# New engine orders, PSUM banks and buffers between the two mixtures of a two-layer recurrent kernel

**Trace summary.** The page is one execution under the profiler, slowest core; times in us unless marked ns, Lnnn a source line. Parts: engine busy times, 40 slices in busy tenths (PEclk is TensorE's granted clock), DMA queues, the critical chain, the costliest instruction groups (busy, mean ns, idle before and its releaser), DMA issues. The chain is left out here.

```text
span 1201.7 us, 18211 instructions
## 1 busy us (share of the span) xinstructions
PE 1008.9 (84%) x5032; PEld 418.2 (35%) x5032; DVE 870.2 (72%) x1795; ACT 768.9 (64%) x1460; POOL 609.1 (51%) x632
## 2 busy tenths in 40 slices
PE   4699999999898999778998989989999874888870
PEld 3123232333333322133443443434344332454440
DVE  4698889898989898845777676767676553555554
ACT  1066666667676777666776767767777533777751
POOL 5422323332332312356678869686878630355555
PEclk9999999999999999989999999999999976999995
DMA  2462825131331402789998989896879424122126
GB/s 62 75 133 64 200 73 107 38 58 41 53 66 27 75 11 60 185 221 206 223 170 209 184 200 186 195 220 161 216 157 192 101 103 148 46 65 75 59 79 241
DMA packets 118757, 149.72 MB, mean 125 GB/s; under 512 B 18217, under 2 KB 72089, under 8 KB 118223
## 3 DMA queue, kind: packets, MB, share of 16 engines
q1 hardware_dynamic: 111854, 139.65, 50.2%
q0 software_dynamic: 6272, 8.94, 2.4%
q10 hardware_dynamic: 544, 0.13, 0.2%
HBM read 109.44 MB, written 40.04 MB: 124 GB/s over the span
## 5 line engine op out<-in xcount | busy, mean ns | idle before, releaser
L762 ACT ACTIVATE a_probs<-a_score 128x512 f32<-128x512 f32 x512 | 293.1, 597 | 126.7 <-PE a_score L843 120.1
L940 DVE TENSOR_REDUCE a_mx<-a_mxps 128x2 f32<-128x1024 f32 x256 | 306.0, 1213 | 38.1 <-PE a_mxps L834 37.5
L1539 POOL TENSOR_TENSOR m_hidl<-m_hid,m_hidh 128x512 f16<-128x512 f32 x222 | 258.0, 1176 | 98.3 <-ACT m_hidh L1602 92.7
L1811 DVE TENSOR_TENSOR m_hid<-m_h,p_gates 128x512 f32<-128x512 f32 x215 | 146.3, 686 | 73.4 <-ACT m_h L1608 53.2
L1608 ACT ACTIVATE m_h<-m_h 128x512 f32<-128x512 f32 (+1 forms) x264 | 153.5, 582 | 36.6 <-PE m_h L1716 33.7
L1602 ACT ACTIVATE m_hidh<-m_hid 128x512 f16<-128x512 f32 x222 | 137.7, 620 | 53.6 <-DVE m_hid L1811 39.1
L855 PE MATMUL a_ops<-a_probs,a_vst 128*32 128x512 f32 x1024 | 136.4, 605 | 0.8 <-ACT a_probs L762 0.8
L1694 PE MATMUL m_y<-m_hidh,p_wdh 128*128 128x512 f16 (+1 forms) x264 | 100.6, 381 | 27.6 <-POOL m_hidl L1539 25.9
L2103 POOL DMA_INDIRECT t_picked<-e_yrow,p_rows x77 | 76.1, 988 | 89.5 <-DVE e_yrow L2236 67.4
L2247 DVE SCALAR_TENSOR_TENSOR e_hidl<-e_h,e_hidh 128x468 f16<-128x468 f32 (+1 forms) x96 | 57.9, 603 | 73.9 <-ACT e_hidh L2119 45.6
L843 PE MATMUL a_score<-a_qstack,a_kstack 128*128 128x512 f16 x256 | 96.9, 384 | 8.6 <-ACT a_probs L762 7.0
(11 more groups left out here) (263 smaller groups left out, 1882.9 us busy)
## 6 DMA issues: line engine op xcount, KB each, us to landing
p_gates<-t_cw SPq DMA_DIRECT2D x256, 256.0 KB
t_slots<-p_blank SPq DMA_DIRECT2D x8, 723.9 KB
p_rows<-t_slots SPq DMA_DIRECT2D x7, 723.9 KB
t_qparts<-a_qparts SPq DMA_DIRECT2D x32, 128.0 KB
t_picked<-p_blank SPq DMA_DIRECT2D x8, 512.0 KB
p_raw<-up SPq DMA_DIRECT2D x8, 512.0 KB, 5.5
p_raw<-down SPq DMA_DIRECT2D x8, 512.0 KB, 6.3
a_xin<-x SPq DMA_DIRECT2D x8, 256.0 KB, 3.7
```

The costliest lines, as they stand in the source:

```text
L762: act.activation(probs[:, kt % 2, g, :], score[:, g % 2, :], ACT.Exp, scale=SCALE / (QS * QS)).then_inc(exp_done, 1)
L940: dve.tensor_reduce(mx[ahead % 2][:, j // 2, g:g + 2], mxps[:, j % 2, :, :], AX.X, ALU.max).then_inc(mx_done, 1)
L1539: pool.tensor_tensor(hidl[0:r0, k % r, :], hid[0:r0, k % r, :], hidh[0:r0, k % r, :], ALU.subtract).then_inc(lo_done[0], 1)
L1811: dve.tensor_tensor(gated, h, gates[:, q % (SLOTS * GROUP), :], ALU.mult).then_inc(mul_done, 1)
```

**Starting point.**

| what | value |
|---|---|
| time, median of 3 runs | 1192.91 us (1192.29 to 1193.06) |
| the profiled execution's own time | 1204.18 us |
| its span | 1201.7 us |
| mean granted TensorE clock | 0.966 of full |
| TensorE, matmuls busy | 1008.9 us (84%) |
| VectorE busy | 870.2 us (72%) |
| ScalarE busy | 768.9 us (64%) |
| GpSimd busy | 609.1 us (51%) |

**Task.**

```python
x = x + s * g                          # layer 0: attention times gated mixture
xn = _layernorm(x, axis=-1)
# s = _L1_attn_ref(xn, W, b, ln_w, ln_b):
gates = jnp.einsum('bsd,gd->bsg', x, W) + b
f, i, o, z_raw = jnp.split(gates, 4, axis=-1)
f, i, o, z = sigmoid(f), sigmoid(i), sigmoid(o), tanh(z_raw)
def step(c, fioz_t):
    c = f_t * c + i_t * z_t
    h = o_t * jnp.tanh(_layer_norm(c, ln_w, ln_b))
    return (c, h)
# g = _silu(_L1_ffn_ref(xn, router_w, w1, w2)): 8 experts, top 2, capacity 1281
logits = xf @ router_w.T
...
rank = cumulative count of the tokens of each expert, up to this one
buf = zeros.at[flat_e, slot].add(xf[token_id])
h = silu(einsum('ech,ehf->ecf', buf, w1)); out_buf = einsum('ecf,efh->ech', h, w2)
x = x + s * g
```

**Modification.** The lists of the engines' orders behind the last unit are new, GpSimd has a list of its own (`POOL_END`) in place of its loop, and the PSUM banks of these steps are assigned anew. In the new lists TensorE has the gates of batch 7 before cT of batch 6 and nT of batch 5, and VectorE has the normalization and s1 of batch 4 earlier. Batches 6 and 7 have their own SBUF buffers, laid over the rings of the units; the moments and deviations have four buffers in place of two. The counter of cn and s1 is split in two. The wait for the stores of s moves from the end of the mixture phase to the head of SyncE's part of the expert phase.

```diff
-PE_END = ((4, "f"), (7, "prodT"), (4, "i"), (4, "z"), (4, "o"), (7, "xnT"), (7, "logits"), (4, "cT"), (5, "f"), (5, "i"),
-          (7, "rank"), (5, "z"), (5, "o"), (4, "nT"), (5, "cT"), (4, "sR"), (6, "f"), (6, "i"), (6, "z"), (6, "o"),
-          (6, "cT"), (5, "nT"), (7, "f"), (7, "i"), (7, "z"), (7, "o"), (5, "sR"), (7, "cT"), (6, "nT"), (6, "sR"),
-          (7, "nT"), (7, "sR"))
...
+PE_END = ((4, "f"), (4, "i"), (7, "prodT"), (4, "z"), (4, "o"), (5, "f"), (5, "i"), (4, "cT"), (5, "z"), (7, "xnT"),
+    (5, "o"), (7, "logits"), (4, "nT"), (6, "f"), (6, "i"), (4, "sR"), (7, "rank"), (6, "z"), (5, "cT"), (6, "o"), (7,
+    "f"), (7, "i"), (7, "z"), (7, "o"), (6, "cT"), (5, "nT"), (5, "sR"), (7, "cT"), (6, "nT"), (7, "nT"), (6, "sR"),
+    (7, "sR"))
+ACT_END = ((7, "g"), (4, "f"), (4, "i"), (4, "z"), (4, "o"), (7, "x1"), (5, "f"), (5, "i"), (5, "z"), (7, "xnT"), (5,
+    "o"), (4, "nT"), (6, "f"), (7, "share"), (6, "i"), (4, "sR"), (6, "z"), (6, "o"), (7, "f"), (7, "i"), (7, "z"),
+    (7, "o"), (5, "nT"), (5, "sR"), (6, "nT"), (7, "nT"), (6, "sR"), (7, "sR"))
...
-           (4, "caggr"), (7, "top0"), (7, "top1"), (5, "lin_f"), (7, "share"), (7, "slots"), (4, "cnorm"), (5, "iz"),
-           (5, "scan"), (4, "s1"), (5, "cstats"), (5, "caggr"), (6, "lin_f"), (6, "iz"), (6, "scan"), (6, "cstats"),
-           (6, "caggr"), (5, "cnorm"), (7, "lin_f"), (7, "iz"), (7, "scan"), (5, "s1"), (7, "cstats"), (7, "caggr"),
-           (6, "cnorm"), (6, "s1"), (7, "cnorm"), (7, "s1"))
+    (4, "caggr"), (5, "lin_f"), (5, "iz"), (4, "cnorm"), (7, "top0"), (7, "top1"), (4, "s1"), (7, "share"), (5,
+    "scan"), (7, "slots"), (5, "cstats"), (5, "caggr"), (6, "lin_f"), (6, "iz"), (6, "scan"), (5, "cnorm"), (6,
+    "cstats"), (6, "caggr"), (5, "s1"), (7, "lin_f"), (7, "iz"), (7, "scan"), (7, "cstats"), (7, "caggr"), (6,
+    "cnorm"), (7, "cnorm"), (6, "s1"), (7, "s1"))
+POOL_END = ((7, "rstd"), (4, "crstd"), (7, "send"), (7, "send"), (5, "crstd"), (7, "send"), (7, "send"), (7, "send"),
+    (7, "send"), (7, "send"), (7, "send"), (6, "crstd"), (7, "crstd"))
...
+END_BANK = {(4, "f"): 5, (4, "i"): Y_BANK, (4, "z"): 5, (4, "o"): Y_BANK, (5, "f"): 4, (5, "i"): Y_BANK, (4, "cT"): 5,
+            (5, "z"): Y_BANK, (5, "o"): 3, (4, "nT"): 5, (6, "f"): 3, (6, "i"): 4, (4, "sR"): 5, (7, "rank"): "xnT",
+            (6, "z"): 4, (5, "cT"): Y_BANK, (6, "o"): 5, (7, "f"): "xnT", (7, "i"): 5, (7, "z"): 3, (7, "o"): 5, (6,
+            "cT"): 4, (5, "nT"): Y_BANK, (5, "sR"): Y_BANK, (7, "cT"): 3, (6, "nT"): 4, (7, "nT"): 3, (6, "sR"): 4,
+            (7, "sR"): 3}
...
     def early(self):
 
-        return self.index() < 2
+        return self.index() < 2 or self.index() >= BATCH - 2
+
+    def room(self):
+
+        return self.p + 2 * (self.index() >= BATCH - 2)
...
+        def buffers(name, late):
+            return [sb(f"{name}{p}", [P, TOK])[:] for p in range(2)] + late
+
+        def wide_part(t, k):
+            return t[:].rearrange("p r x -> p (r x)").bitcast(F32)[:, k * TOK:k * TOK + TOK]
...
-        tg = {g: [sb(f"tanh_{g}{p}", [P, TOK]) for p in range(2)] for g in "io"}
-        gate_f, cell, s1 = ([sb(f"{n}{p}", [P, TOK]) for p in range(2)] for n in ("gate_f", "cell", "s1"))
-        cn = [sb(f"cn{p}", [P, TILES, D]) for p in range(2)]
+        tg = {g: buffers("tanh_" + g, [hid[:, k, :], hid[:, k + 1, :]]) for g, k in (("i", 0), ("o", 2))}
+        gate_f = buffers("gate_f", [hid[:, 4, :], hid[:, 5, :]])
+        cell, s1, cn = (buffers(n, [wide_part(t, k) for t in (hidh, hidl)]) for k, n in enumerate(("cell", "s1", "cn")))
...
             for late in PUT_OFF[1:]:
                 store_s(stage_of(late))
-            for p in range(2):
-                sp.wait_ge(s_out[p], 16 * PASSES)
             sp.wait_ge(x_out, 16 * BATCH)
...
-            inverse_std(LAST)
-            inverse_cell_std(stage_of(PUT_OFF[0]))
-            for j in range(SENDS):
-                send(LAST, j)
-                if j == SENDS // 2 - 1:
-                    inverse_cell_std(stage_of(PUT_OFF[1]))
-            for late in PUT_OFF[2:]:
-                inverse_cell_std(stage_of(late))
+            places = iter(range(SENDS))
+            for b, name in POOL_END:
+                if name == "rstd":
+                    inverse_std(stage_of(b))
+                elif name == "crstd":
+                    inverse_cell_std(stage_of(b))
+                else:
+                    send(stage_of(b), next(places))
...
         @block.sync
         def _(sp):
+            for p in range(2):
+                sp.wait_ge(pre.s1_out[p], 16 * PASSES)
             kept_rows(sp, scratch, kept, kept_in)
```

More of the change, by code:

```diff
@@ L143, in __init__ @@
         self.gate_in = [sem(f"gate_in{k}") for k in range(SLOTS)]
+        self.s1_out = [sem(f"s1_out{p}") for p in range(2)]
         self.blank = sb("blank", [P, REC])
@@ L1135 @@
 XN_RING = len(PUT_OFF) + 1
-PE_END = ((4, "f"), (7, "prodT"), (4, "i"), (4, "z"), (4, "o"), (7, "xnT"), (7, "logits"), (4, "cT"), (5, "f"), (5, "i"),
-          (7, "rank"), (5, "z"), (5, "o"), (4, "nT"), (5, "cT"), (4, "sR"), (6, "f"), (6, "i"), (6, "z"), (6, "o"),
-          (6, "cT"), (5, "nT"), (7, "f"), (7, "i"), (7, "z"), (7, "o"), (5, "sR"), (7, "cT"), (6, "nT"), (6, "sR"),
-          (7, "nT"), (7, "sR"))
-ACT_END = ((7, "g"), (4, "f"), (4, "i"), (4, "z"), (4, "o"), (7, "x1"), (7, "xnT"), (5, "f"), (5, "i"), (7, "share"), (5, "z"),
-           (5, "o"), (4, "nT"), (4, "sR"), (6, "f"), (6, "i"), (6, "z"), (6, "o"), (5, "nT"), (7, "f"), (7, "i"),
-           (7, "z"), (7, "o"), (5, "sR"), (6, "nT"), (6, "sR"), (7, "nT"), (7, "sR"))
@@ L1150 @@
-Y_BANK = NBANKS + HBANKS[0]
[L1151 to L1155, removed]
+PE_END = ((4, "f"), (4, "i"), (7, "prodT"), (4, "z"), (4, "o"), (5, "f"), (5, "i"), (4, "cT"), (5, "z"), (7, "xnT"),
+    (5, "o"), (7, "logits"), (4, "nT"), (6, "f"), (6, "i"), (4, "sR"), (7, "rank"), (6, "z"), (5, "cT"), (6, "o"), (7,
+    "f"), (7, "i"), (7, "z"), (7, "o"), (6, "cT"), (5, "nT"), (5, "sR"), (7, "cT"), (6, "nT"), (7, "nT"), (6, "sR"),
+    (7, "sR"))
@@ L1185, in bank_plan @@
             continue
-        if key[1] in ROUTE:
+        if key[1] in ("prodT", "xnT"):
             use(key, turn % NBANKS)
@@ L1203 @@
        "st_in": (32, 0), "ep_in": (32, 0), "route_full": (len(ROUTE), 0), "gates_full": (len(GATES), 0),
-       "x_out": (16, 0), "cell": (3, 0), "moments": (2 * TILES, 0), "inverse": (2, 0), "c_rel": (2, 0), "dma": (16, 0),
+       "x_out": (16, 0), "cell": (3, 0), "sums": (2, 0), "moments": (2 * TILES, 0), "inverse": (2, 0), "dma": (16, 0),
        "tiles": (TILES, 0), "logits": (1, 0), "sent": (16 * SENDS, 0)}
@@ L1333, in mixture_phase @@
         stats, mv = sb("stats", [P, TILES, 6]), sb("mv", [P, TILES, 2])
-        cstats, cmv = ([sb(f"{n}{p}", [P, TILES, k]) for p in range(2)] for n, k in (("cstats", 6), ("cmv", 2)))
+        cstats, cmv = ([sb(f"{n}{p}", [P, TILES, k]) for p in range(4)] for n, k in (("cstats", 6), ("cmv", 2)))
         vareps, rstd = (sb(n, [P, TILES, 1]) for n in ("vareps", "rstd"))
-        cvareps, crstd = ([sb(f"{n}{p}", [P, TILES, 1]) for p in range(2)] for n in ("cvareps", "crstd"))
+        cvareps, crstd = ([sb(f"{n}{p}", [P, TILES, 1]) for p in range(4)] for n in ("cvareps", "crstd"))
         rec = [sb(f"rec{p}", [P, TILES, REC]) for p in range(2)]
@@ L1381, in mixture_phase @@
         lo_done = (sem("pool_lo_done"), sem("dve_lo_done"))
-        x_added, x_kept, gate_done = (sem(n) for n in ("x_added", "x_kept", "gate_done"))
+        x_kept, gate_done = sem("x_kept"), sem("gate_done")
         g_done, prod_done, x_out = sem("g_done"), sem("prod_done"), sem("x_out")
@@ L1386, in mixture_phase @@
         xnT_rel, sR_rel = sem("xnT_rel"), sem("sR_rel")
-        rank_rel, c_rel = sem("rank_rel"), sem("c_rel")
+        rank_rel, cn_rel, s1_rel = sem("rank_rel"), sem("cn_rel"), sem("s1_rel")
         lg_full = sem("lg_full")
@@ L1393, in mixture_phase @@
         c_moments, c_inverse = sem("c_moments"), sem("c_inverse")
-        bias_done, s_out = sem("bias_done"), [sem(f"s_out{p}") for p in range(2)]
+        bias_done, s_out = sem("bias_done"), pre.s1_out
         top, tgap_done, shared_out, counting = (sem(n) for n in ("top", "tgap", "shares", "counting"))
@@ L1430, in bank_free @@
             else:
-                eng.wait_ge(c_rel, old.n("c_rel", 1 + (use == "nT")))
+                eng.wait_ge(cn_rel if use == "cT" else s1_rel, old.n("once", 1))
         JOB_AT = {(0, 0, 0, 8): 0, (0, 0, 0, 16): 1, (0, 0, 0, 24): 2, (0, 0, 1, 12): 3, (0, 1, 0, 12): 4,
@@ L1563, in inverse_cell_std @@
                 pool.wait_ge(c_moments, b.n("moments", 2 * TILES))
-                pool.tensor_scalar(cvareps[b.p][:], cmv[b.p][:, :, 1:2], 4 * LN_EPS, None, ALU.add).then_inc(c_inverse, 1)
+                pool.tensor_scalar(cvareps[b.index() % 4][:], cmv[b.index() % 4][:, :, 1:2], 4 * LN_EPS, None, ALU.add).then_inc(c_inverse, 1)
                 pool.wait_ge(c_inverse, b.n("inverse", 1))
```

(48 more changed lines are left out.)

**Forecast.** List order was taken to bound the stretch before the experts, then GpSimd's scatters. Last copy 13 to 17 us earlier plus 1.5 for the moved wait gave 14.5 to 18.5; forecast 15.5 less, 1177.4 us, range 1173.5 to 1183.

**Effect.** Change in run time: -1.3%.

The changed kernel takes 1177.6 us (median of 4, 1177.18 to 1178.73) against 1192.99 us (median of 4, 1192.29 to 1193.57): ratio 0.9873, 95% interval 0.9856 to 0.989, 15.4 us less. The prediction said 1177.4 us.

What follows compares the result with a forecast made beforehand.

Steps and rivals of the forecast that it cites:

- The order of the lists bounds the stretch, no engine is near its limit: Last mixture matmul to first experts' matmul, layer 0: of 57.3 us TensorE busy 34.2, VectorE 31.3, ScalarE 18.0; list order bounds.
- Batch 7's gates stand behind cn of batch 5, then its recurrence runs alone: TensorE stands 2.91 us before batch 7's gates at 987.16; new lists put them ahead, ending near 973 to 980.
- The next limit is GpSimd, whose eight scatters end at 982 at the latest, with the inverse deviations (crstd) of batches 6 and 7 behind them: After the routing's slots at about 969 to 970, scatters of 1.27 us each hold up the last two normalizations.
- The last copy ends at about 990 to 994: End of the mixture's last row copy, in place of 1007.13: 13 to 17 us less.
- the sum: Earlier last copy plus moved wait: 14.5 to 18.5 us less; forecast 15.5 after a little off for missed engine hops.
- The moved wait: 1.5 us: Between last copy and experts' first transpose: takes away 1.8 of 2.85 us, less the store's issue, estimated 1.5 us.
- The experts' rows should be there: At the expert phase's start: rows are loaded soon after the scatters, and the phase moves forward unchanged.
- case for slower: TensorE drops to half clock early and shared banks chain four batches' gates, delaying routing: about 1196 us, chance 0.02.

**Why the prediction was right, and where it was right by luck.**

The main cause of the 15.4 us: every engine works through one fixed list, and in the old lists early steps stood behind steps of another chain. Batch 4's transpose cT and then its normalization each stood ready for 4.4 us behind the routing of batch 7, and all later recurrences behind them. The new lists let the recurrences go on sooner: in them these two steps start within 0.2 us of their data. From batch 4's scan to the experts' first transpose it took 54.7 us before and 38.4 us after. With the old lists and banks alone put back into the changed kernel, and its buffers and its moved wait kept, the time went back to 1190.91 us (kernel before beside it: 1192.6) and the stretch to 50.3 us. So the lists, with the banks that belong to them, made most of it: 11.9 of the 16.3 us of the stretch. Of the other 4.4 us, 1.9 are the moved wait; 2.5 arise around two gates of batch 6, which ran at the full clock in one trace (1.88 us) and at half in the other (3.62 us). As such a difference also came between runs of one and the same order, these 2.5 us are not put down to the buffers. How much of the 11.9 us the new banks made was not tried apart from the lists, and neither whether the new lists would run as fast with shared buffers.

- **"The order of the lists bounds the stretch, no engine is near its limit": right.** The engines other than TensorE are as busy as before, in 16.3 us less.
- **"Batch 7's gates stand behind cn of batch 5, then its recurrence runs alone": true as a sight, but it is the last link and not the first.** Its gates began at 968.21 in place of 987.16, but most of that was not theirs to gain: with the gates alone put behind cT of batch 6 and nT of batch 5 again (and batch 5's store out of the way) the stretch grew by 3.6 us, some 0.4 of it from another cause. With batch 4's normalization and product put back behind batch 7's routing it grew by 5.7 us. In the kernel before, cT of batch 4 was 4.5 us later, its normalization 9.1 us, batch 5's 12.3, batch 7's 18.2: each step that is held holds all that stand behind it. The two undone parts, both with the new banks, add up to 9.3 us of the 15.4 us between the stretch with the old lists (50.3) and the one of the new lists with the store out of the way (34.9). What the rest is made of, among the steps put forward in the lists (cT of batch 4 ahead of the routing's transpose and logits, batch 5's normalization ahead of batch 6's moments), and by how much the parts help each other, was not isolated.
- **"The next limit is GpSimd, whose eight scatters end at 982 at the latest, with the inverse deviations (crstd) of batches 6 and 7 behind them": the step that failed.** The scatters ended at 980.1, but batch 7's moments ended at 981.4, so its inverse deviation (begun at 981.5) could hardly have begun earlier. With batch 6's inverse deviation taken out from behind the last three scatters, the stretch was 35.0 us against 34.9. From its scan on, the limit is batch 7's own chain (transpose, moments, inverse deviation, normalization); the two limits fell within 0.1 us of each other, and that this step did not spoil the number was luck.
- **"The last copy ends at about 990 to 994": it ended at 992.5, for another reason.** The chain was quicker than forecast: its last transposes ended at 988.3, so the copy could have ended at 989. It stood 4.28 us, 3.5 of them after its transposes had ended, for the buffer that it shares with batch 5: the store of batch 5's rows, ready since 977.6, was issued only from 983.19, since SyncE's list had the wait for the scatters and the loads of the experts' rows (2.2 MB) ahead of it, and it landed at about 991.8. With that store issued first the stretch fell by 3.5 us, to 34.9 (median 1175.14 us). The diff did not touch this order; it came to matter since the recurrences had become quicker than what SyncE waits for. This term was missing from the sum, and the chain was over-estimated by 3 us against the middle of the forecast (989 for 992); that the two nearly cancelled was luck too.
- **"The moved wait: 1.5 us": right, a little low.** Put back, it was a wait of 1.8 us, and the gap from the last copy to the experts went from 0.97 to 2.84 us.
- **"The experts' rows should be there": right**, even when the expert phase began 3.5 us earlier still.
- **What the prediction's sum had no term for: TensorE's clock** (the clock stands there only in the time of batch 7's gates and in the case for slower). For the same work TensorE was busy 29.98 us before and 21.94 us after, at a granted clock of 0.69 and 0.80, a mixture of the two levels 1.2 and 2.4 GHz. With batch 7's gates put back behind the two steps, TensorE stood 3.48 us, then took 1.09 us for four transposes in place of 0.63, and 5.6 us for batch 7's gates in place of 4.0. So a held step can cost twice, by the wait and by the slower work behind it; these 1.6 us are most of why that run lost 3.6 us where 1.4 were forecast. A stand is not the whole of it: behind one of 1.3 us, in one and the same order, two gates ran at a granted clock of 1.00 in some runs and of 0.51 in another (1.88 and 3.50 us). The Trainium skill, "TensorE: Matmul & The Clock Gate", section "HAM oscillation — how this bites in real kernels", tells of the same pattern for matmuls that wait for loads: each wait sends the next group back to the slow clock. The trace agrees, with the waits here for VectorE (with batch 4's normalization put back TensorE stood 3.63 us for it, then took 3.26 us for two gates that take 1.88).

The strongest case for slower, a late routing by shared banks that make the gates wait for each other, did not come: the routing's slots came 1.3 us earlier than before.

**What to carry to other kernels.**

In a tail of short dependent steps on engines that work through fixed lists, read for each step how long it stood ready before it ran, beginning with the first one of the stretch: that is where the delay of all later ones starts, and the place where it looks worst (here the last recurrence alone) can be the smaller part to mend: 3.6 us here, against 5.7 for the earlier one. After such a list gets quicker, look at SyncE's list too: a store that frees a buffer must not stand behind a wait for something that comes later. When two limits lie within a microsecond of each other, a right sum does not tell which one binds; taking one away does.

**What the runs showed of the hardware.**

- A store of 256 KB with nothing ahead of it landed 2.3 us from its issue; one of the same size issued right behind 2.2 MB of loads on SyncE's queue landed after 8.6 us, while the DMA engines moved some 300 GB/s. The Trainium skill, "DMA: Bandwidth & Descriptors", section "Queues, rings and completion order", says that each DMA engine takes the descriptors of a ring in order; the 8.6 us fit that, but no view here shows when the loads themselves landed.
- TensorE's f32 transposes of four 128x128 blocks took 0.63 us at the full and 1.09 us at the half clock, a gate of 128x512 f32 about 0.9 and 1.8 us. Where the clock is half is not fixed by the order: the same two gates took 1.88 us in three runs and 3.32 and 3.50 us in two others.
- Scatters on GpSimd that follow one another start every 1.27 us, of which 0.30 are issue; the first one behind a stand or another operation took 1.09 in place of 0.97 us, with the next start 1.4 us behind it.
